# Reordering the first steps and the tail of an embedding, interaction-network and top-MLP kernel

## The chip, the cores and the metric

The kernel runs on one core of one Trainium2 chip. The metric is device time in microseconds (us) of one execution, the median of several runs. A profiled execution stands beside it; its span is counted from the first to the last recorded instruction, and all times of trace rows are microseconds from the span's start. Engines: PE is TensorE (PEld its weight loads), DVE VectorE, ACT ScalarE, POOL GpSimd, SP SyncE. SPq and ACTq mark the DMA issues of SP and ACT.

## The reference

512 samples, 39 embedding tables of width 32, a compressed interaction network of three layers with 200 units each, then a small MLP. Cut to what matters:

```python
e = jnp.stack([tbl_f[ids[:, f]] for f in range(39)], axis=1)        # x: 512 x 39 x 32
hidden = x
for i in range(3):
    z = jnp.einsum('bmd,bnd->bmnd', x, hidden).reshape(B, -1, D)
    cur = relu(jnp.einsum('bcd,co->bod', z, Ws[i]) + bs[i][None, :, None])
    if i != 2: hidden, direct = cur[:, :100, :], cur[:, 100:, :]
    else:      direct = cur
    finals.append(direct)
z = jnp.sum(jnp.concatenate(finals, axis=1), axis=-1)                # 512 x 400
h = jnp.concatenate([z, dense_ctx], axis=1)                          # 512 x 416
h = relu(h @ W_top1 + b_top1); h = relu(h @ W_top2 + b_top2); y = h @ W_top3
```

All of it is float32. The three layers are nearly the whole work.

## The kernel before

**Blocks and phases.** The work is cut into 64 blocks: four chunks of 128 samples, and in each chunk 16 pairs of embedding dimensions. A block passes through three phases on PE: B (layer 0), A (layer 1) and C (layer 2). They are staggered: step i of the main loop runs B of block i+3, A of block i and C of block i-1. So three B phases (called B -3, B -2 and B -1 after their step) run alone first; step 0 has B and A, and step 64 has C alone. Below, "B 1" or "A 0" is a phase by its step.

**Granules.** A phase is a row of granules (3 in B, 11 in A and in C), each up to three weight tiles. For a granule DVE multiplies x with the hidden rows (`product`, L682), ACT rounds the product to a high part (`high_part`, L529), POOL or DVE makes the low part (`low_part`, L476 and L728; DVE takes the six offsets in `DVE_LOW`, L42), and PE multiplies both parts with the weights (`granule`, L811). z has 6 slots, so DVE and ACT can be up to six granules ahead of PE. Offsets 0 to 24 number the granules of a step: 0 to 2 are B, 3 to 13 A, 14 to 24 C.

**Evacuation.** After a phase: ACT copies the low half of the sum out (`copy_low`, L573), DVE adds it (`add_halves`, L740), ACT takes the first 100 units (`take_hidden`, L583), DVE transposes them (`turn_hidden`, L769) and adds the other units to `pooled` (`pool_direct`, L748). PE may reuse an accumulator only after that. The transposed hidden goes to DRAM in four DMAs (`store_hidden`, L370, on SP) and comes back spread over partitions in pairs (`load_pair`, L382). `turn_hidden` waits until the store of the evacuation before has landed, since there is one `hidden_transposed`. The tables in L42 to L47 say at which offset each engine does its share, and `EARLY_EVAC`, `EARLY_USER` and `EARLY_ACC` (L90 to L93) give other places and accumulators for the first phases.

**x.** POOL gathers 39 rows per sample of a chunk (L468). DVE transposes x in four sub-chunks per chunk (`turn_x`, L670), each of which waits for the DMA stores of the one before; sixteen small DMAs store a sub-chunk (`store_x`, L321). A sub-chunk holds the x of four blocks. `turn_at` (L76) says where DVE does it. x is loaded per phase by `load_shifted` (for B) and `repeat_x` (for A and C).

**Order.** Every engine runs its own instruction list in order, written out by these loops. SP's list is L424 to L462: one wait in it holds back all that stand behind.

```python
EARLY_EVAC = {("B", -3): (-1, QB), ("B", -2): (0, QB), ("B", -1): (0, QB + 2), ("A", 0): (1, QB + 2)}
```

Here QB is 3 and QA is 11, so (-1, QB) is step -1, offset 3.

**Tail.** After the last C phase PE transposes `pooled` (16 matmuls, L851), ACT copies the result into `ht` (L627), and PE runs the MLP: 16 matmuls for the first layer (L858), 8 for the second (L863), 2 for the last (L868).

## Time and profile before

| | us |
|---|---|
| median of 3 runs | 2733.21 (2732.79 to 2733.59) |
| profiled execution, its own time | 2733.22 |
| its span | 2731.1 |
| PE busy | 2634.4 (96%) |
| POOL busy | 2152.6 (79%) |
| DVE busy | 1967.7 (72%) |
| ACT busy | 1534.5 (56%) |

Read the table as follows. The span is the part that the trace shows; the 2.1 us between it and the execution's own time lie before the first and behind the last recorded instruction. PE is busy for all but about 97 us of the span. Busy shares are averages over a start, a long regular middle and a tail, so they don't say which engine sets the pace in each.

### The profile page before, as it was taken

To read this page: it belongs to the slowest core of one execution; us is meant where nothing else is said; L and a number is where in the kernel's file an instruction comes from. 1 tells how busy PE (TensorE), PEld (TensorE's weight loads), DVE (VectorE), ACT (ScalarE), POOL (GpSimd) and SP (SyncE) were. 2 spreads that over 40 slices of the span, in tenths; PEclk is the share of its full clock that TensorE was granted. 3 is DMA by queue.
4 is the path that set the end of the run, shared out by engine and by line. 5 is a ranking of instruction groups with operands and counts; after the bars stand their busy time and mean duration, and the time that the engine had idled before them with its cause. 6 is when DMAs were issued, how large, how long until landed. Compare 5 with 4: busy or idle time off the path is not lost.

```text
span 2731.1 us, 50351 instructions
## 1 busy us (share of the span) xinstructions
PE 2634.4 (96%) x17756; PEld 2614.5 (96%) x17756; DVE 1967.7 (72%) x2729; ACT 1534.5 (56%) x2286; POOL 2152.6 (79%) x1376
## 2 busy tenths in 40 slices
PE   1699999999999999999999999999999999999998
PEld 1689999999999999999999999999999999999996
DVE  3477777777777777777777777777777777777773
ACT  4355555555555555555655555555555555555552
POOL 5588888877888888877888888887877877777772
PEclk9899999999999999999999999999999999999999
DMA  4443443444444444444444344444444434434340
GB/s 156 116 138 111 128 131 109 131 124 128 131 125 122 118 129 122 117 126 128 128 129 129 110 130 128 115 125 125 129 125 127 123 113 126 129 109 128 101 114 23
DMA packets 331216, 331.39 MB, mean 121 GB/s; under 512 B 197180, under 2 KB 223025, under 8 KB 330855
## 3 DMA queue, kind: packets, MB, share of 16 engines
q1 hardware_dynamic: 324275, 325.41, 41.6%
q0 software_dynamic: 4992, 2.57, 0.6%
q8 instruction: 139, 2.28, 0.3%
q14 instruction: 114, 0.93, 0.1%
q10 hardware_dynamic: 1696, 0.20, 0.0%
HBM read 307.07 MB, written 20.97 MB: 120 GB/s over the span
## 4 chain that ended last, share of the span: by engine, by line
PE 93%; POOL 2%; SPq 1%; issue 1%; DMA 1%; DVE 0%; ACT 0%; ACTq 0%; DVEq 0%; POOLq 0%
PE acc_C L829 27%; PE acc_A L829 26%; PE acc_C L837 16%; PE acc_A L837 15%; PE acc_B L829 5%; PE acc_B L837 3%; POOL x_gathered L468 1%; POOL z_low L484 1%; SPq L325 0%; DMA x_repeated<-x_transposed_dram 0%; DMA hidden_dram_B<-hidden_transposed 0%; PE acc_C L858 0%; SPq L399 0%; PE acc_B L863 0%; PE x_spread L858 0%
## 5 line engine op out<-in xcount | busy, mean ns | idle before, releaser
L484 POOL TENSOR_TENSOR z_low<-z_full,z_high 128x768 fp32r<-128x768 f32 (+3 forms) x1216 | 2003.2, 1673 | 510.7 <-ACT z_high L537 505.2
L537 ACT ACTIVATE z_high<-z_full 128x768 fp32r<-128x768 f32 (+3 forms) x1216 | 937.5, 776 | 662.8 <-PE acc_A L837 214.6
L724 DVE TENSOR_TENSOR z_full<-x_spread,hidden_repeated 128x768 f32<-128x768 f32 x896 | 824.0, 949 | 204.3 <-issue 179.1
L829 PE MATMUL acc_C<-weights,z_high 128*128 128x400 f32 (+1 forms) x3996 | 858.2, 348 | 11.0 <-ACT z_high L537 6.9
L829 PE MATMUL acc_A<-weights,z_high 128*128 128x400 f32 x3968 | 848.5, 347 | 13.6 <-DVE pooled L766 11.3
L829 PEld LDWEIGHTS acc_C<-weights,z_high 128*128 128x128 f32 (+1 forms) x3996 | 687.0, 190 | 11.5 <-DVE pooled L766 4.2
L829 PEld LDWEIGHTS acc_A<-weights,z_high 128*128 128x128 f32 x3968 | 679.6, 190 | 14.0 <-DVE pooled L766 11.5
L837 PEld LDWEIGHTS acc_C<-weights,z_low 128*128 128x128 f32 (+1 forms) x3996 | 552.2, 191 | 0.8 <-POOL z_low L484 0.8
L837 PE MATMUL acc_C<-weights,z_low 128*128 128x200 f32 (+1 forms) x3996 | 550.2, 271 | 0.2 <-POOL z_low L484 0.2
L837 PEld LDWEIGHTS acc_A<-weights,z_low 128*128 128x128 f32 x3968 | 545.4, 191 | 5.0 <-POOL z_low L484 3.7
L837 PE MATMUL acc_A<-weights,z_low 128*128 128x200 f32 x3968 | 545.1, 271 | 2.4 <-POOL z_low L484 2.4
L537 ACT ACTIVATE z_high<-acc_B 128x768 fp32r<-128x768 f32 x384 | 311.6, 811 | 344.9 <-DVE acc_B L724 178.5
L737 DVE TENSOR_TENSOR z_low<-acc_B,z_high 128x768 fp32r<-128x768 f32 x384 | 366.6, 955 | 158.7 <-ACT z_high L537 157.7
L724 DVE TENSOR_TENSOR acc_B<-x_spread,hidden_repeated 128x768 f32<-128x768 f32 x384 | 371.1, 966 | 55.7 <-DMA hidden_repeated<-hidden_dram_A 9.1
L829 PE MATMUL acc_B<-weights,z_high 118*128 118x400 f32 x868 | 191.7, 348 | 4.7 <-ACT z_high L537 3.1
L570 ACT ACTIVATE x_spread<-x_repeated 128x512 f32<-128x512 f32 x256 | 152.1, 595 | 43.4 <-DVE acc_B L724 36.1
L468 POOL DMA_INDIRECT x_gathered<-tbl,idx x156 | 149.1, 956 | 32.0 <-issue 23.0
L829 PEld LDWEIGHTS acc_B<-weights,z_high 118*128 118x128 f32 x868 | 147.1, 191 | 5.4 <-issue 3.6
L746 DVE TENSOR_TENSOR acc_C<-acc_C,low_half 128x400 f32<-128x400 f32 x66 | 38.5, 583 | 157.6 <-ACT low_half L581 157.6
L703 DVE TENSOR_TENSOR z_full<-x_shifted,x_spread 118x768 f32<-118x768 f32 x186 | 132.8, 769 | 18.0 <-DMA x_shifted<-x_transposed_dram 16.2
L837 PEld LDWEIGHTS acc_B<-weights,z_low 117*128 117x128 f32 x868 | 124.1, 191 | 1.7 <-POOL z_low L484 1.5
L837 PE MATMUL acc_B<-weights,z_low 117*128 117x200 f32 x868 | 124.5, 271 | 0.5 <-POOL z_low L484 0.5
(81 smaller groups left out, 586.7 us busy)
## 6 DMA issues: line engine op xcount, KB each, us to landing
hidden_repeated<-hidden_dram_B SPq DMA_DIRECT2D x320, 240.0 KB
hidden_repeated<-hidden_dram_A SPq DMA_DIRECT2D x320, 240.0 KB
x_shifted<-x_transposed_dram SPq DMA_DIRECT2D x61, 819.0 KB
x_repeated<-x_transposed_dram SPq DMA_DIRECT2D x128, 360.0 KB
hidden_dram_A<-hidden_transposed SPq DMA_DIRECT2D x256, 32.0 KB
hidden_dram_B<-hidden_transposed SPq DMA_DIRECT2D x254, 32.0 KB
x_repeated<-x_transposed_dram SPq DMA_DIRECT2D x128, 60.0 KB
x_three_times<-x_transposed_dram SPq DMA_DIRECT2D x62, 117.0 KB
```

Of the source, the lines that this page charges most:

```text
L468: pool.indirect_dma_start(xg[:, f, :], None, tables[f], bass.IndirectOffsetOnAxis(idx[:, c, f:f + 1], 0)).then_inc(gathered_early if f < E ...
L484: pool.tensor_tensor(zl[0:k, s, 0:n, :], full_of(*key)[0:k, 0:n, :], zh[0:k, s, 0:n, :].bitcast(f32), ALU.subtract).then_inc(low_pool, 1)
L537: act.activation(zh[0:k, s, 0:n, :], full_of(*key)[0:k, 0:n, :], ACT.Copy).then_inc(zh_done, 1)
L570: act.activation(xps[:, 2 * bank:2 * bank + 2, :], xb[:, s, 2 * bank:2 * bank + 2, :], ACT.Copy).then_inc(x_spread, 1)
L703: dve.tensor_tensor(zf[0:K0 + 1, s, 0:n, :], shifted[0:K0 + 1, TG * q:TG * q + n, :], xps[0:K0 + 1, 0, :].unsqueeze(1).to_broadcast([K0 + ...
L724: dve.tensor_tensor(full_of(*key), xps[:, 0:J, :], hr[:, k % HR_SLOTS, q % 2, :].unsqueeze(1).to_broadcast([P, J, COLS]), ALU.mult).then_i ...
L737: dve.tensor_tensor(zl[0:k, s, 0:n, :], full_of(*key)[0:k, 0:n, :], zh[0:k, s, 0:n, :].bitcast(f32), ALU.subtract).then_inc(low_dve, 1)
L746: dve.tensor_tensor(total, total, low_sb[:, :, :], ALU.add).then_inc(sum_done, 1)
L829: pe.matmul(halves[:, e, 0:2 * UNITS], zh[0:k_high, s, u, e * P:(e + 1) * P], weights[0:k_high, w, :], start=(q == 0 and u == 0), stop=False)
L837: last = pe.matmul(halves[:, e, UNITS:2 * UNITS], zl[0:k_low, s, u, e * P:(e + 1) * P], weights[0:k_low, w, 0:UNITS], start=False, stop=(l ...
```

## The change

It rewrites the schedule of the start and of the tail, and moves one kind of DMA for the whole run.

- `turn_at`: sub-chunk 1 of x is transposed right behind the products of B -3 instead of in A 0, sub-chunk 2 in A 1 instead of at offset 14 of step 0, sub-chunk 3 in step 2 instead of step 1. `fetch_at`: the gathers of chunk 1 begin in step 2 instead of step 1.
- `EARLY_EVAC`: B -3 and B -2 are evacuated a step earlier, A 0 one offset earlier.
- SP's list of the start is written out by hand: the x loads of the four first B phases in a row, then a quarter of sub-chunk 1's x stores, half of the hidden store of B -3, another quarter, and so on.
- All hidden stores except four DMAs of the two first ones move from SP to ACT, in every step: four issues at offset 13 (B) and four at offset 24 (A).
- The last phase C 64 uses the accumulator of A, and C 63 is evacuated at offset 16 of step 64, behind two granules of C 64. All but the last chunk's part of `pooled` for the two C quarters, and all of the other quarters, are transposed on PE inside C 64, behind the granule at offset 22. Four of the sixteen first-layer matmuls run while C 64 is evacuated.
- `ht` lives in `x_repeated` instead of `hidden_repeated`.

```diff
-        return [(-4, 0), (0, 4), (0, 14), (1, 4)][n]
+        return [(-4, 0), (-AHEAD, QB), (1, 4), (2, 4)][n]
...
-        return 1 + f // 4, (4, 10, 16, 22)[f % 4]
+        return 2 + (f + 1) // 4, (4, 10, 16, 22)[(f + 1) % 4]
...
-EARLY_EVAC = {("B", -3): (-1, QB), ("B", -2): (0, QB), ("B", -1): (0, QB + 2), ("A", 0): (1, QB + 2)}
+STORE_AT = {"B": 13, "A": 24}
+EARLY_EVAC = {("B", -3): (-2, QB), ("B", -2): (-1, QB), ("B", -1): (0, QB + 2), ("A", 0): (1, QB + 1),
+              ("C", BLOCKS - 1): (BLOCKS, QB + QA + 2)}
+EARLY_STORE = {("B", -3): (-2, QB), ("B", -2): (-1, QB), ("B", -1): (0, QB + 4), ("A", 0): (1, QB + 3)}
+SHARED_STORE = (("B", -3), ("B", -2))
+EARLY_USER = {("B", -1): ("B", -3), ("B", 0): ("B", -2), ("C", 1): ("B", 0), ("C", BLOCKS): ("A", BLOCKS - 1)}
+EARLY_ACC = {("B", -3): "B", ("B", -2): "C", ("B", -1): "B", ("B", 0): "C", ("C", BLOCKS): "A"}
...
+            load_shifted(-3)
+            load_shifted(-2)
+            load_shifted(-1)
+            load_shifted(0)
+            store_x(1, (0,))
+            store_shared("B", -3)
+            store_x(1, (1,))
+            repeat_x("A", 0)
+            load_pair("A", 0, 0)
+            store_shared("B", -2)
+            for p in range(1, 4):
+                load_pair("A", 0, p)
+            load_extra("A", 0)
+            load_pair("A", 0, 4)
+            store_x(1, (2, 3))
...
+            def store_hidden(kind, i):
+
+                act.wait_ge(hidden_turned, HIDDEN[kind, i])
+                for dst, src in hidden_quarters(kind, i, range(2 if (kind, i) in SHARED_STORE else 0, 4)):
+                    act.dma_start(dst, src).then_inc(hidden_stored, 16)
...
+                        if exists(kind, j) and EARLY_STORE.get((kind, j), (j, STORE_AT[kind])) == (i, o):
+                            store_hidden(kind, j)
...
+                    if (i, o) == (BLOCKS, max(DVE_LOW)):
+
+                        pe.wait_ge(pooled_done, PHASE["C", BLOCKS - 1])
+                        for k in range(4):
+                            turn_sums(k, range(CHUNKS if k < 2 else CHUNKS - 1))
...
+            for m in range(2):
+                first_top(m, range(2))
             pe.wait_ge(pooled_done, len(PHASE))
```

The order of the instructions shows it at four places.

DVE, the first phases, before (B -2 reads from `hidden_repeated`, B -1 from `x_repeated`, B 0 from `x_shifted`):

```order
L703 TENSOR_TENSOR z_full<-hidden_repeated,x_spread 118x768 x2
L703 TENSOR_TENSOR z_full<-hidden_repeated,x_spread 118x256
L703 TENSOR_TENSOR z_full<-x_repeated,x_spread 118x768 x2
L703 TENSOR_TENSOR z_full<-x_repeated,x_spread 118x256
L800 MEMSET x_repeated 128x2x256
L746 TENSOR_TENSOR acc_B<-acc_B,low_half 128x2x200
L777 STREAM_TRANSPOSE hidden_transposed<-hidden_taken_out 128x256
L762 SCALAR_TENSOR_TENSOR pooled<-acc_B,pooled 128x100
L766 SCALAR_TENSOR_TENSOR pooled<-acc_B,pooled 128x100
```

and in the change:

```order
L701 STREAM_TRANSPOSE x_transposed<-x_gathered 128x512
L725 TENSOR_TENSOR z_full<-hidden_repeated,x_spread 118x768 x2
L725 TENSOR_TENSOR z_full<-hidden_repeated,x_spread 118x256
L768 TENSOR_TENSOR acc_B<-acc_B,low_half 128x2x200
L799 STREAM_TRANSPOSE hidden_transposed<-hidden_taken_out 128x256
L784 SCALAR_TENSOR_TENSOR pooled<-acc_B,pooled 128x100
L788 SCALAR_TENSOR_TENSOR pooled<-acc_B,pooled 128x100
L725 TENSOR_TENSOR z_full<-x_repeated,x_spread 118x768 x2
L725 TENSOR_TENSOR z_full<-x_repeated,x_spread 118x256
L822 MEMSET x_repeated 128x2x256
```

The evacuation of B -3 (acc_B) has moved from behind the products of B -1 to before them, and the transpose of x's sub-chunk 1 stands ahead of B -2.

SP, what follows the loads of A 0's hidden pairs, before (the eight `hidden_dram_B` stores are those of B -2 and B -1, the sixteen `x_transposed_dram` stores sub-chunk 1):

```order
L399 DMA hidden_repeated<-hidden_dram_B 120x1x512
L402 DMA hidden_repeated<-hidden_dram_B 8x512
L376 DMA hidden_dram_B<-hidden_transposed 64x4x32 x8
L325 DMA x_transposed_dram<-x_transposed 32x4x32 x16
L340 DMA x_three_times<-x_transposed_dram 117x1x256
L344 DMA x_shifted<-x_transposed_dram 117x1x1792
```

and in the change:

```order
L404 DMA hidden_repeated<-hidden_dram_B 120x1x512
L407 DMA hidden_repeated<-hidden_dram_B 8x512
L332 DMA x_transposed_dram<-x_transposed 32x4x32 x8
L347 DMA x_three_times<-x_transposed_dram 117x1x256
L351 DMA x_shifted<-x_transposed_dram 117x1x1792
```

The hidden stores are gone from there (two halves stand earlier on SP, the rest on ACT), and only half of the x stores is left in front of the load of B 1's x.

ACT, around offset 13 of every step, before:

```order
L591 ACTIVATE hidden_taken_out<-acc_B 128x2x100
L537 ACTIVATE z_high<-z_full 128x768
L570 ACTIVATE x_spread<-x_repeated 128x512
L537 ACTIVATE z_high<-acc_B 128x768
L570 ACTIVATE x_spread<-x_repeated 128x512
L537 ACTIVATE z_high<-z_full 128x256
```

and in the change:

```order
L604 ACTIVATE hidden_taken_out<-acc_B 128x2x100
L550 ACTIVATE z_high<-z_full 128x768
L583 ACTIVATE x_spread<-x_repeated 128x512
L550 ACTIVATE z_high<-acc_B 128x768
L610 DMA hidden_dram_B<-hidden_transposed 64x4x32 x4
L583 ACTIVATE x_spread<-x_repeated 128x512
L550 ACTIVATE z_high<-z_full 128x256
```

Four DMA issues have come in ahead of the second half of C's x spread, for which the first product of the C phase waits.

PE, the end, before:

```order
L829 MATMUL acc_C<-weights,z_high 128x400 x2
L837 MATMUL acc_C<-weights,z_low 128x200 x2
L851 MATMUL acc_B<-ident,pooled 100x128 x8
L851 MATMUL acc_A<-ident,pooled 100x128 x8
L858 MATMUL acc_C<-hidden_repeated,x_gathered 128x512 x8
L858 MATMUL x_spread<-hidden_repeated,x_gathered 128x512 x8
```

and in the change:

```order
L866 MATMUL acc_B<-ident,pooled 100x128 x8
L866 MATMUL acc_C<-ident,pooled 100x128 x6
L851 MATMUL acc_A<-weights,z_high 128x400 x6
L859 MATMUL acc_A<-weights,z_low 128x200 x6
L851 MATMUL acc_A<-weights,z_high 128x400 x2
L859 MATMUL acc_A<-weights,z_low 128x200 x2
L872 MATMUL x_spread<-x_repeated,x_gathered 128x512 x4
L866 MATMUL acc_C<-ident,pooled 100x128 x2
L872 MATMUL acc_A<-x_repeated,x_gathered 128x512 x4
L872 MATMUL x_spread<-x_repeated,x_gathered 128x512 x4
L872 MATMUL acc_A<-x_repeated,x_gathered 128x512 x4
```

Fourteen of the sixteen transposes stand inside the last phase, and four first-layer matmuls stand ahead of the last two transposes.

## Rows read from the trace of the kernel before

**Rows 1.** Waits of PE in the whole run (who for whom: us, times, longest)

```profile
PE acc_A L829 <- DVE pooled L766: 11.3, 1, 11.3
PE acc_C L829 <- ACT z_high L537: 6.9, 2, 3.8
```

**Rows 2.** Windows: the start, the next 65 us, the middle of the run

```profile
core 0: us, PE busy (x) PEld busy (x) DVE busy (x) ACT busy (x) POOL busy (x), PEclk, DMA share, GB/s
59.00:140.00 81.00, 54.29 (x290) 50.75 (x291) 34.18 (x54) 27.39 (x47) 43.13 (x28) 0.87 0.44 120
140.00:205.00 65.00, 62.94 (x412) 60.70 (x411) 47.61 (x65) 36.89 (x55) 53.49 (x36) 0.98 0.52 145
205.00:2672.00 2467.00, 2467.00 (x16836) 2466.99 (x16835) 1845.17 (x2564) 1424.70 (x2127) 2008.90 (x1265) 1.00 0.43 123
```

**Rows 3.** Timeline, ACT, start (start, us, line, operation, [idle before, releaser])

```profile
73.58 2.02 ACT L537 ACTIVATE z_high<-z_full 118x768 fp32r<-118x768 f32 x3 [5.12 <-DVE z_full L703]
...
79.58 0.49 ACT L581 ACTIVATE low_half<-acc_B 128x400 f32<-128x400 f32 x1
...
85.17 0.60 ACT L570 ACTIVATE x_spread<-x_repeated 128x512 f32<-128x512 f32 x1 [1.45 <-DMA x_repeated<-x_transposed_dram]
```

**Rows 4.** Timeline, PE, start: first granules of B 0, B 1, A 1, C 1

```profile
90.44 2.37 PE L829 MATMUL acc_C<-weights,z_high 118*128 118x400 f32 x6 [4.07 <-DVE pooled L766]
...
121.99 1.91 PE L829 MATMUL acc_B<-weights,z_high 118*128 118x400 f32 x6 [3.10 <-ACT z_high L537]
...
139.37 2.37 PE L829 MATMUL acc_A<-weights,z_high 128*128 128x400 f32 x6 [11.31 <-DVE pooled L766]
...
159.30 1.28 PE L829 MATMUL acc_C<-weights,z_high 128*128 128x400 f32 x6
```

**Rows 5.** Timeline, DVE, start

```profile
100.16 0.45 DVE L777 STREAM_TRANSPOSE hidden_transposed<-hidden_taken_out 128x256 f32<-128x256 f32 x1 [5.16 <-DMA hidden_dram_B<-hidden_transposed]
...
120.02 2.15 DVE L703 TENSOR_TENSOR z_full<-x_shifted,x_spread 118x768 f32<-118x768 f32 x3 [5.09 <-DMA x_shifted<-x_transposed_dram]
...
134.26 1.04 DVE L679 STREAM_TRANSPOSE x_transposed<-x_gathered 128x512 f32<-128x512 f32 x1 [8.18 <-DMA x_transposed_dram<-x_transposed]
```

**Rows 6.** Timeline, POOL, start: low parts of A 0 from its third granule

```profile
102.87 13.39 POOL L484 TENSOR_TENSOR z_low<-z_full,z_high 128x768 fp32r<-128x768 f32 x8 [6.96 <-ACT z_high L537]
```

**Rows 7.** Timeline, SP, start: stores of x, load of B 1's x

```profile
103.21 8.03 SPq L325 DMA_DIRECT2D x_transposed_dram<-x_transposed  x16
...
114.74 0.84 SPq L344 DMA_DIRECT2D x_shifted<-x_transposed_dram  x1
```

**Rows 8.** The tile hidden_transposed: ns min/median/max of a store's issue

```profile
L376 SPq DMA_DIRECT2D hidden_dram_A<-hidden_transposed x256: 606/611/1679, 138.9 to 2666.5; - x128
...
L605 ACTq DMA_DIRECT2D hidden_dram_B<-hidden_transposed x2: 586/644/703, 81.6 to 82.6; - x2
```

**Rows 9.** Timeline, ACT and PE, step in mid-run

```profile
1406.65 0.59 ACT L570 ACTIVATE x_spread<-x_repeated 128x512 f32<-128x512 f32 x1
...
1409.30 0.82 ACT L537 ACTIVATE z_high<-acc_B 128x768 fp32r<-128x768 f32 x1 [1.34 <-PE acc_A L837]
...
1416.66 1.28 PE L829 MATMUL acc_C<-weights,z_high 128*128 128x400 f32 x6
...
1434.85 1.27 PE L829 MATMUL acc_B<-weights,z_high 118*128 118x400 f32 x6
```

**Rows 10.** Timeline, PE, end of C 63, C 64 and tail

```profile
2676.24 0.36 PE L837 MATMUL acc_C<-weights,z_low 128*128 128x200 f32 x2
...
2680.43 2.34 PE L829 MATMUL acc_C<-weights,z_high 128*128 128x400 f32 x6 [3.82 <-ACT z_high L537]
...
2703.37 1.08 PE L851 MATMUL acc_B<-ident,pooled 128*100 128x128 f32 x8 [2.01 <-DVE pooled L766]
...
2713.20 7.03 PE L858 MATMUL x_spread<-hidden_repeated,x_gathered 104*128 104x512 f32 x16
...
2720.07 7.03 PE L863 MATMUL acc_B<-z_full,x_shifted 128*128 128x512 f32 x16
```

More of the change, by code:

```diff
@@ L368, in repeat_x, with store_shared @@
                              ).then_inc(xb_loaded[kind], 16)
-            def store_hidden(kind, i):
-                if not exists(kind, i):
-                    return
+            def store_shared(kind, i):
                 sp.wait_ge(hidden_turned, HIDDEN[kind, i])
-                for dst, src in hidden_quarters(kind, i, range(2 if (kind, i) == SHARED_STORE else 4)):
+                for dst, src in hidden_quarters(kind, i, range(2)):
                     sp.dma_start(dst, src).then_inc(hidden_stored, 16)
@@ L424, in _ @@
             store_x(0, range(2))
-            for i in range(-AHEAD, 1):
-                load_shifted(i)
-            for i in range(-AHEAD, BLOCKS + 1):
-                repeat_x("A", i + 1)
-                load_pair("A", i, 4)
-                for kind, j in EARLY_EVAC:
-                    if kind == "B" and EARLY_EVAC[kind, j][0] == i:
-                        store_hidden(kind, j)
+            load_shifted(-3)
[13 more added lines that the diff above has]
+            store_x(1, (2, 3))
+            for i in range(BLOCKS + 1):
+                if i:
+                    repeat_x("A", i + 1)
+                    load_pair("A", i, 4)
                 for p in range(4):
@@ L436, in _ @@
                         store_x(TURNS[i, 4], (p,))
-                if i >= 0:
-                    load_shifted(i + 1)
-                if ("B", i) not in EARLY_EVAC:
-                    store_hidden("B", i)
+                load_shifted(i + 1)
+                if i == 0:
+                    repeat_x("A", 1)
                 load_extra("C", i)
@@ L620, in _ @@
                         high_part(kind, i, q)
-            for k in range(4):
-                act.wait_ge(top_t, k + 1)
-                if k == 0:
-                    act.wait_ge(z_done, N_GRANULES)
-                act.activation(ht[0:HALF, k, :], turn_ps[k][0:HALF, :], ACT.Copy).then_inc(top_copied, 1)
+            for n, (k, c0, c1) in enumerate(LATE_COPIES):
+                act.wait_ge(top_t, len(EARLY_COPIES) + n + 1)
+                copy_sums(k, c0, c1)
             act.wait_ge(top_loaded, 6 * 16)
@@ L840, in granule, with turn_sums, first_top @@
                 last.then_inc(pe_used, 1)
+            def turn_sums(k, chunks):
+                for c in chunks:
+                    last = pe.matmul(turn_ps[k][0:HALF, c * P:(c + 1) * P], pooled[:, c, k * HALF:(k + 1) * HALF],
+                                     ident[:, :], start=True, stop=True, is_transpose=True)
+                last.then_inc(top_t, 1)
+            def first_top(m, ks):
+                for k in ks:
+                    last = pe.matmul(h1_ps[m], w1t[:, k, m * P:(m + 1) * P], ht[:, k, :], start=(k == 0), stop=(k == 3))
+                return last
             for i in range(-AHEAD, BLOCKS + 1):
@@ L846, in _ @@
                         granule(kind, i, q)
-            pe.wait_ge(pooled_done, len(PHASE))
-            for k in range(4):
-                for c in range(CHUNKS):
-                    last = pe.matmul(turn_ps[k][0:HALF, c * P:(c + 1) * P], pooled[:, c, k * HALF:(k + 1) * HALF],
-                                     ident[:, :], start=True, stop=True, is_transpose=True)
-                last.then_inc(top_t, 1)
-            pe.wait_ge(top_loaded, 6 * 16)
-            pe.wait_ge(top_copied, 4)
+                    if (i, o) == (BLOCKS, max(DVE_LOW)):
+                        pe.wait_ge(pooled_done, PHASE["C", BLOCKS - 1])
+                        for k in range(4):
+                            turn_sums(k, range(CHUNKS if k < 2 else CHUNKS - 1))
+            pe.wait_ge(top_loaded, 6 * 16)
+            pe.wait_ge(top_copied, 2)
+            for m in range(2):
+                first_top(m, range(2))
+            pe.wait_ge(pooled_done, len(PHASE))
+            for k in range(2, 4):
+                turn_sums(k, range(CHUNKS - 1, CHUNKS))
+            for m in range(2, 4):
+                first_top(m, range(2))
+            pe.wait_ge(top_copied, 6)
             for m in range(4):
-                for k in range(4):
-                    last = pe.matmul(h1_ps[m], w1t[:, k, m * P:(m + 1) * P], ht[:, k, :], start=(k == 0), stop=(k == 3))
-                last.then_inc(top_mm, 1)
+                first_top(m, range(2, 4)).then_inc(top_mm, 1)
             for k in range(4):
```

32 lines of the change are left out of this document (16 added, 16 removed).

## The prediction

> **What bounds the kernel now.** I first read who PE waited for. The long waits are few: 11.3 us once for `pooled`, and 6.9 us in two waits for high parts [rows 1]. The windows say where they lie. In the middle, 205 to 2672 us, PE is busy in all 2467.0 us at full clock, so nothing there can be won except on PE itself. In the first 81 us after 59 it is busy for 54.3 at a mean clock of 0.87, and in the next 65 us it lacks 2.1 us [rows 2]. The tail has one wait of 3.82 us ahead of C 64 and then the MLP [rows 10]. The change leaves PE's phases alone, so its worth lies in these two ends, and its danger in the middle, where each step now has eight more DMA issues on ACT.
>
> **Scale.** A phase of A or C takes 1434.85 - 1416.66 = 18.2 us [rows 9]: ten full granules of 1.76 and a third of one. B, two and two thirds of a granule less overlap, takes about 4.2.
>
> **The start, in order of time.** Until B -2 nothing moves except the transpose of sub-chunk 1 (1.04 us, as in [rows 5]), which fits into DVE's wait for B -2's x.
>
> *B -3's evacuation.* It begins with ACT's copy, at 79.58 now, and the store is issued at 81.6 [rows 3, 8]. It moves to behind B -2's high parts, which end at 73.58 + 2.02 = 75.6 [rows 3]. The store is issued at 77.5, two halves of two issues on ACT and on SP. ACT is held by it until 79.2 and only then spreads x for B -1, whose products come some 3 us later, at 79.7. PE doesn't lose by that: it can start B -1 at 81.6, and now it waits for an evacuation that begins at 79.58 and takes 2.4, so until 82.0.
>
> *B 0.* `repeat_x` for A 0 now waits for a memset behind B -1's products and so is issued 3 us later too; it lands just ahead of the spread at 85.17 now [rows 3], so I expect 88.2. ACT spreads it ahead of B 0's high parts, and PE begins B 0 at 89.6 (now 90.44 [rows 4]). That is nearly nothing, and the low clock that PE shows after this wait (six matmuls in 2.37 us against 1.28 [rows 4]) may stay.
>
> *A 0.* Here DVE waits 5.16 us for the landing of B -2's hidden store, which stands on SP behind A 0's loads [rows 5]. With that store issued near 85 to 87.5 the wait goes, and the third granule's low part starts at 97.7 instead of 102.87. From there POOL sets the pace, before and after: eight low parts, seven of them full, in 13.39 us, about 1.8 each [rows 6]. B -1's store on ACT, four issues of 0.65, costs up to 0.5 of it. A 0 now ends at 121.99 - 3.10 = 118.9 [rows 4]; after, at 113.9.
>
> *B 1.* PE waits 3.10 us for it, because its x is loaded behind sixteen x stores that SP issues from 103.21 in 8.03 us; the load goes out at 114.74 and its product runs at 120.02 [rows 4, 5, 7]. After the change eight stores are left, issued at 94 behind A 0's last pair and landed at 100.6; the load ends 4.4 us behind its issue at 106.9, ahead of the 111 at which DVE asks for it. So B 1 follows A 0 without a gap and at full clock: end at 118.1 instead of 139.37 - 11.31 = 128.1.
>
> *A 1.* DVE stands 8.18 us in `turn_x` until x stores have landed, with A 0's evacuation behind it, and PE waits 11.31 us for that; then the first granules run at half clock, and A 1 takes 159.30 - 139.37 = 19.9 us instead of 18.2 [rows 4, 5]. After the change the evacuation stands before the transpose and no store is outstanding. But something new is late: evacuation (2.4), transpose (1.04), the second product (0.95) and its high part (0.85) now follow A 0's end directly, and PE waits some 1.3 us for A 1's second granule. A 0's store then holds ACT for 2.6 to 3.3 us ahead of the fourth high part, at about 125.7. POOL has six full low parts behind it, 6 x 1.8 = 10.9, and PE ends 3.0 us behind the last: A 1 ends at about 140 instead of 159.3. **Gain so far 19.3 us.**
>
> *C 1 and step 2.* Of the 2.1 us that PE lacks up to 205 [rows 2] a part goes, because C 1's pairs are loaded with less in front; sub-chunk 3 moves there instead. I take 1.5 of it; the bounds are 2.1 and, if the moved stores make C 2's pairs late, a loss of 2.
>
> **The middle.** Per step, eight issues leave SP and come to ACT. One costs 0.61 us on SP; the only two on ACT took 0.59 and 0.70 [rows 8]. So a store holds ACT for 2.6 us, at most 3.3 with the gap seen between those two. At offset 13 it stands ahead of the x spread that C's first product waits for. That spread is at 1406.65, C's first high part ends at 1410.12, and PE needs it at 1416.66: a lead of 6.5 us [rows 9]. After the store 3.2 or more are left, and the lead grows again, since ACT and DVE need some 2.9 us for two granules and PE 3.5. At offset 24 there is a B phase of 4.2 us in between. Cost: 0. If the lead were gone, each microsecond of a store beyond it would be paid 62 times.
>
> **The tail.** Now from C 63's end at 2676.6 to the second layer's start at 2720.07: 43.5 us [rows 10]. After, added up on PE: two granules of C 64, whose parts are ready as they no longer stand behind C 63's evacuation, 3.5; a short wait for the third, 0.2; the other granules, 18.2 - 3.5 = 14.7, at full clock (now the first six matmuls take 2.34 us [rows 10]); fourteen transposes, of which eight take 1.08 [rows 10], 1.7; four first-layer matmuls at 7.03 / 8 = 0.86 start to start [rows 10], 3.4, under which C 64 is evacuated (2.2 us now); two transposes, 0.3; twelve matmuls, 10.3. Sum 34.1. **Gain 9.4.** Bounds: 8 if C 64's early parts are late, 10 if the transposes hide.
>
> **Sum.** 19.3 + 1.5 + 0 + 9.4 = 30.2. Against the profiled execution's own 2733.22 (its median neighbour is 2733.21, so no correction) that gives **2703.0 us**.
>
> **A rule against part of it.** DVE's 5.16 us wait ended with a landing, but the store had stood behind ten issues on SP before it went out [rows 5], so I book the issue order as the cause. The Trainium skill, "DMA: Bandwidth & Descriptors", section "Issuing engines are not separate DMA queues", says that issuing from several engines saves only the sequencer's issue time, which is usually small beside the transfer. By that rule the three early hidden stores would save only their issues and the start would stay bound by transfers, near 2715. That is the first rival, below, priced from rows.
>
> **The rivals.**
>
> *The transfers bound the start* (chance 0.12). The DMA engines' share was 0.44 from 59 to 140 us, and 0.52 in the 65 us behind it [rows 2]. If the small x stores, moved into the loads, delay these as much as the order saves, then only SP's issues are saved: three hidden stores of 2.6 and eight x stores of 0.5, 12 us less the 3 us by which B -1's products come later: 9. Time 2733.2 - 9 - 9.4 = 2714.8. Against it: a share under one half leaves room. For it: three of DVE's waits in the start end with a landing [rows 5].
>
> *The new lateness in A 1 doesn't show* (0.10). If ACT and POOL keep their lead there, A 1 ends near 137, the gain is 22.5 + 2 + 10, and the time 2698.7.
>
> *ACT becomes the bound in the middle* (0.03). The mechanism is the four issues at offset 13: it decides from a hold of 6.5 us on, 1.6 us per issue. One issue on SP took 1.68 [rows 8], so such durations exist, but the median is 0.61. At 2 us per issue a step would lose 1.5, 62 steps 93 us, and the time would be 2733.2 - 30.2 + 93 = 2796, slower than before.
>
> *The change doesn't do what it says* (0.02). A wait in SP's rewritten list, such as that for B -3's transposed hidden, could hold back the x loads behind it, and the start would gain nothing while the tail, delayed by as much, gives its 9 back: about 2732. The order shows the x loads ahead of that wait, which speaks against it.
>
> **How the numbers follow.** My forecast has 0.73, with a range of its own of 2699 to 2709: 4 us to either side from A 1 and step 2, and 2 more above for B 0. The range for 8 in 10 takes in the second rival and most of the first: 2698 to 2715. Within 0.2% (5.5 us, about what a measurement of this kernel can tell from no change) lies only the last rival, 0.02; slower by more than that is the third, 0.03; all else is faster, 0.95.
>
> **What would show it.** C 1's first matmul on PE at about 140 instead of 159.3; no wait of PE above 4 us behind B -3; DVE's waits of 5.16 and 8.18 gone; PE busy in all of 205 to 2650; ACT's stores of about 2.6 us per four; C 64 directly behind C 63 and some 34 us to the second layer. A gap of PE in every step ahead of C would prove me wrong, as would A 0 ending near 118.

## The result and the profile after

| | before | change |
|---|---|---|
| median, us | 2733.0 (2728.16 to 2733.59, 4 runs) | 2701.88 (2700.63 to 2703.2, 4 runs) |
| ratio | | 0.9891, 95% interval 0.9878 to 0.9903 |
| profiled execution, own time | 2733.22 | 2700.63 |
| its span | 2731.1 | 2698.8 |

The change is 31.1 us faster by the medians and 32.6 by the two profiled executions. The forecast was 2703.0, with 2698 to 2715 as its range.

The page of the kernel after, its head and its busy times (share of the span, number of instructions):

```profile
span 2698.8 us, 50352 instructions
## 1 busy us (share of the span) xinstructions
PE 2628.7 (97%) x17756; PEld 2606.7 (97%) x17756; DVE 1967.1 (73%) x2729; ACT 1533.1 (57%) x2288; POOL 2156.2 (80%) x1376
```

PE's busy time is 5.7 us shorter: it runs less of it at the low clock, and the other engines' busy time is the same within 4 us. The rest of the gain is waiting that has gone. The waits of PE in the whole run say how much is left of it (who for whom: us, times, longest):

```profile
PE acc_B L851 <- ACT z_high L550: 2.3, 2, 2.0
PE acc_A L859 <- POOL z_low L497: 1.5, 2, 0.9
PE acc_C L851 <- ACT z_high L550: 1.5, 1, 1.5
...
PE acc_A L851 <- DVE pooled L788: 0.3, 1, 0.3
```

The 11.3 us for `pooled` has become 0.3, and the longest wait behind the load of the first x is 2.0 us [rows 1]. The windows of the start, the next 65 us and the middle:

```profile
core 0: us, PE busy (x) PEld busy (x) DVE busy (x) ACT busy (x) POOL busy (x), PEclk, DMA share, GB/s
59.00:140.00 81.00, 74.00 (x437) 68.45 (x438) 49.70 (x75) 40.08 (x66) 59.40 (x37) 0.96 0.54 152
140.00:205.00 65.00, 63.28 (x420) 60.57 (x419) 48.77 (x69) 37.28 (x58) 51.04 (x33) 1.00 0.48 135
185.00:2650.00 2465.00, 2465.00 (x16823) 2464.99 (x16822) 1842.85 (x2562) 1423.31 (x2128) 2014.73 (x1268) 1.00 0.43 123
```

From 59 to 140 us PE is busy for 74.0 instead of 54.3 us, at a clock of 0.96 instead of 0.87; the middle is as full as it was [rows 2]. Now the start step by step. PE's timeline (start, us, line, operation, [idle before, releaser]):

```profile
79.90 1.63 PE L851 MATMUL acc_B<-weights,z_high 118*128 118x400 f32 x6 [1.97 <-ACT z_high L550]
...
83.12 2.25 PE L851 MATMUL acc_B<-weights,z_high 117*128 117x400 f32 x6
...
87.49 1.33 PE L851 MATMUL acc_C<-weights,z_high 118*128 118x400 f32 x6
...
92.25 1.27 PE L851 MATMUL acc_A<-weights,z_high 128*128 128x400 f32 x6
...
111.23 1.28 PE L851 MATMUL acc_B<-weights,z_high 118*128 118x400 f32 x6
...
115.98 1.36 PE L851 MATMUL acc_A<-weights,z_high 128*128 128x400 f32 x6 [0.34 <-DVE pooled L788]
...
118.71 1.35 PE L851 MATMUL acc_A<-weights,z_high 128*128 128x400 f32 x6 [0.71 <-ACT z_high L550]
...
136.38 1.28 PE L851 MATMUL acc_C<-weights,z_high 128*128 128x400 f32 x6
```

These are B -1, its second granule, B 0, A 0, B 1, A 1, its second granule and C 1. B 1 begins without a gap behind A 0, where PE waited 3.10 us before; A 1 waits 0.34 us instead of 11.31; C 1 begins at 136.38 instead of 159.30 [rows 4]. DVE's timeline at the places of its three long waits:

```profile
70.83 2.15 DVE L725 TENSOR_TENSOR z_full<-hidden_repeated,x_spread 118x768 f32<-118x768 f32 x3 [3.29 <-DMA hidden_repeated<-x_transposed_dram]
...
92.68 0.45 DVE L799 STREAM_TRANSPOSE hidden_transposed<-hidden_taken_out 128x256 f32<-128x256 f32 x1 [0.40 <-ACT hidden_taken_out L604]
...
108.52 2.15 DVE L725 TENSOR_TENSOR z_full<-x_shifted,x_spread 118x768 f32<-118x768 f32 x3 [2.14 <-ACT x_spread L565]
...
115.85 1.09 DVE L701 STREAM_TRANSPOSE x_transposed<-x_gathered 128x512 f32<-128x512 f32 x1
```

The wait of 5.16 us for a hidden store is 0.40 us for ACT now, the 8.18 us for x stores are gone, and B 1's product waits 2.14 us for ACT and not for a load [rows 5]. What is new in the middle stands on ACT (ACTq rows are its DMA issues):

```profile
1401.60 0.58 ACTq L610 DMA_DIRECT2D hidden_dram_A<-hidden_transposed  x1
1401.82 0.83 ACT L550 ACTIVATE z_high<-z_full 128x768 fp32r<-128x768 f32 x1
1402.21 2.44 ACTq L610 DMA_DIRECT2D hidden_dram_A<-hidden_transposed  x3
...
1423.46 0.59 ACTq L610 DMA_DIRECT2D hidden_dram_B<-hidden_transposed  x1
...
1424.08 2.15 ACTq L610 DMA_DIRECT2D hidden_dram_B<-hidden_transposed  x3
1426.33 0.60 ACT L583 ACTIVATE x_spread<-x_repeated 128x512 f32<-128x512 f32 x1 [1.93 <-issue]
```

A store is four issues in 2.8 to 3.0 us, and it keeps the next ACTIVATE waiting for about 2 us. The tail on PE: C 64, its third granule, the six transposes, the first and the second layer:

```profile
2653.65 1.28 PE L851 MATMUL acc_A<-weights,z_high 128*128 128x400 f32 x6
...
2657.55 1.35 PE L851 MATMUL acc_A<-weights,z_high 128*128 128x400 f32 x6 [0.21 <-ACT z_high L550]
...
2670.82 0.82 PE L866 MATMUL acc_C<-ident,pooled 128*100 128x128 f32 x6
...
2673.82 3.62 PE L872 MATMUL x_spread<-x_repeated,x_gathered 104*128 104x512 f32 x8
...
2687.79 7.03 PE L901 MATMUL acc_B<-z_full,x_shifted 128*128 128x512 f32 x16
```

C 63 ends at 2653.8 and C 64 begins at full clock right behind it. Before, PE waited 3.82 us there and ran the first matmuls at half clock [rows 10]. From C 63's end to the second layer it is 34.0 us instead of 43.5. What lies behind the second layer's start is 11.0 us in both.

### The profile page after: what moved, and what is told of

It is laid out like the page before. It is cut to its first block, busy times and chain, and to the rows that moved or that the text cites. A ratio compares the mean times of both kernels' runs of the same rounds, so it can differ in the third digit from the quotient of the medians.

```text
span 2698.8 us, 50352 instructions
## 1 busy us (share of the span) xinstructions
PE 2628.7 (97%) x17756; PEld 2606.7 (97%) x17756; DVE 1967.1 (73%) x2729; ACT 1533.1 (57%) x2288; POOL 2156.2 (80%) x1376
## 4 chain that ended last, share of the span: by engine, by line
PE 93%; POOL 4%; issue 2%; DMA 0%; SPq 0%; DVE 0%; ACTq 0%; ACT 0%; POOLq 0%; DVEq 0%
PE acc_C L851 26%; PE acc_A L851 26%; PE acc_C L859 15%; PE acc_A L859 15%; PE acc_B L851 6%; PE acc_B L859 3%; POOL z_low L497 2%; POOL x_gathered L481 1%; DMA hidden_repeated<-x_transposed_dram 0%; PE x_spread L872 0%; PE acc_B L901 0%; PE acc_A L872 0%; ACTq L540 0%; SPq L351 0%; DMA x_gathered<-tbl,idx 0%
## 5 line engine op out<-in xcount | busy, mean ns | idle before, releaser
L851 PE MATMUL acc_A<-weights,z_high 128*128 128x400 f32 x4030 | 860.9, 347 | 1.3 <-ACT z_high L550 0.9
L851 PE MATMUL acc_C<-weights,z_high 128*128 128x400 f32 (+1 forms) x3934 | 840.4, 347 | 1.5 <-ACT z_high L550 1.5
L851 PEld LDWEIGHTS acc_A<-weights,z_high 128*128 128x128 f32 x4030 | 689.3, 189 | 1.8 <-ACT z_high L550 1.3
L851 PEld LDWEIGHTS acc_C<-weights,z_high 128*128 128x128 f32 (+1 forms) x3934 | 672.5, 189 | 1.9 <-ACT z_high L550 1.9
L859 PEld LDWEIGHTS acc_A<-weights,z_low 128*128 128x128 f32 x4030 | 552.5, 190 | 5.3 <-POOL z_low L497 3.0
L859 PE MATMUL acc_A<-weights,z_low 128*128 128x200 f32 x4030 | 553.6, 271 | 1.5 <-POOL z_low L497 1.5
L859 PEld LDWEIGHTS acc_C<-weights,z_low 128*128 128x128 f32 (+1 forms) x3934 | 541.1, 190 | 3.0 <-POOL z_low L497 2.6
L859 PE MATMUL acc_C<-weights,z_low 128*128 128x200 f32 (+1 forms) x3934 | 540.1, 271 | 1.3 <-POOL z_low L497 1.3
```

Source lines behind the costliest of these rows:

```text
L851: pe.matmul(halves[:, e, 0:2 * UNITS], zh[0:k_high, s, u, e * P:(e + 1) * P], weights[0:k_high, w, :], start=(q == 0 and u == 0), stop=False)
L859: last = pe.matmul(halves[:, e, UNITS:2 * UNITS], zl[0:k_low, s, u, e * P:(e + 1) * P], weights[0:k_low, w, 0:UNITS], start=False, stop=(l ...
```

## The experiments

Times in the text are medians against runs of the kernel before on the same chip; the ratio with its interval is to that kernel. "The change" stands at 2701.88.

### The two ends apart

**Tail alone.** The change with the kernel before's `turn_at`, start and hidden stores:

```diff
-EARLY_EVAC = {("B", -3): (-2, QB), ("B", -2): (-1, QB), ("B", -1): (0, QB + 2), ("A", 0): (1, QB + 1),
+EARLY_EVAC = {("B", -3): (-1, QB), ("B", -2): (0, QB), ("B", -1): (0, QB + 2), ("A", 0): (1, QB + 2),
               ("C", BLOCKS - 1): (BLOCKS, QB + QA + 2)}
...
```

> The start and all hidden stores as before, the tail as in the change. My theory (start and tail add up, middle worth nothing): the tail's term alone, 9.4 us off the 2733 of before, so 2723 to 2725, and C 1's first matmul on PE still near 159. Rival (a tail that only gains because ACT and SP are rearranged in the middle): under 5 us.

Measured: 2722.29 against 2732.07, ratio 0.9968 (0.9955 to 0.9980): 9.8 us. In its list of PE's waits the one of the start is back:

```profile
PE acc_A L841 <- DVE pooled L778: 12.4, 1, 12.4
```

**Start alone** (and the stores on ACT), with the kernel before's tail:

```diff
-              ("C", BLOCKS - 1): (BLOCKS, QB + QA + 2)}
...
-EARLY_USER = {("B", -1): ("B", -3), ("B", 0): ("B", -2), ("C", 1): ("B", 0), ("C", BLOCKS): ("A", BLOCKS - 1)}
-EARLY_ACC = {("B", -3): "B", ("B", -2): "C", ("B", -1): "B", ("B", 0): "C", ("C", BLOCKS): "A"}
+EARLY_USER = {("B", -1): ("B", -3), ("B", 0): ("B", -2), ("C", 1): ("B", 0)}
+EARLY_ACC = {("B", -3): "B", ("B", -2): "C", ("B", -1): "B", ("B", 0): "C"}
```

> The start and the hidden stores as in the change, the tail as before. My theory: the time of the changed kernel plus the tail's 9.4, so 2710 to 2713, with C 1's first matmul on PE near 136 to 140 and the 3.8 us wait of PE ahead of C 64 back. Rival (transfers bind, the start is worth only some 9 us): 2721 or more.

Measured: 2711.7 against 2732.07, ratio 0.9928 (0.9912 to 0.9945): 20.4 us. C 1 began at 139.28, and the wait ahead of C 64 is back, 3.82 us:

```profile
2660.49 2.34 PE L849 MATMUL acc_C<-weights,z_high 128*128 128x400 f32 x6 [3.82 <-ACT z_high L549]
```

The two parts add up to 30.2 us, and the change gains 31.1. So they add, as far as runs can tell whose intervals are 7 and 9 us wide.

### Which part of the start

**The turns alone.** The kernel before with only the new places of sub-chunks 2 and 3 and of chunk 1's gathers:

```diff
-        return [(-4, 0), (0, 4), (0, 14), (1, 4)][n]
+        return [(-4, 0), (0, 4), (1, 4), (2, 4)][n]
...
-        return 1 + f // 4, (4, 10, 16, 22)[f % 4]
+        return 2 + (f + 1) // 4, (4, 10, 16, 22)[(f + 1) % 4]
```

> The kernel before with sub-chunks 2 and 3 of x transposed in steps 1 and 2 (and the gathers of chunk 1 from step 2) as in the change, nothing else. My theory: A 0's evacuation no longer stands behind a transpose that waits 8.2 us for stores, so PE's 11.3 us wait ahead of A 1 shrinks to about 2: 9 to 11 us off 2733, so 2722 to 2724. Rival (the hidden loads of A 1 on SP, interleaved with x stores, would bind next): under 5 us.

Measured: 2723.21 against 2732.07, ratio 0.9967 (0.9956 to 0.9979): 8.9 us. A 1 begins at 131.33 after 1.65 us of waiting instead of 11.31, while B 1 still waits (3.65 us) and C 1 begins at 149.58. DVE's 8.18 us for x stores are gone in its trace. So a transpose of x that stood in front of A 0's evacuation was close to half of the start (the gathers moved with it, and no run takes the two apart). The rest, some 11 us, lies in the issue order, the earlier evacuations and the earlier transpose of sub-chunk 1. Of these only the place of one store was tried by itself.

**One store back behind the loads.** B -2's hidden store entirely on SP, behind A 0's loads, where the kernel before has it:

```diff
+SP_STORE = ("B", -2)
...
-                for dst, src in hidden_quarters(kind, i, range(2)):
+                for dst, src in hidden_quarters(kind, i, range(4 if (kind, i) == SP_STORE else 2)):
...
             load_pair("A", 0, 0)
-            store_shared("B", -2)
             for p in range(1, 4):
                 load_pair("A", 0, p)
             load_extra("A", 0)
             load_pair("A", 0, 4)
+            store_shared("B", -2)
             store_x(1, (2, 3))
```

> The change with B -2's hidden store issued by SP behind A 0's loads, all four DMAs, as before had it. Theory (the place in the issue order was the cause of DVE's 5.2 us wait): the wait comes back, A 0's third granule is 4 to 5 us later, POOL sets the pace from there, so 3 to 5 us over the changed kernel. [...]

Measured: 2703.86, ratio 0.9899 (0.9882 to 0.9915), 2.0 us over the change, where I had said 3 to 5. The two intervals overlap, so the trace has to carry this one. DVE's wait is back:

```profile
95.43 0.45 DVE L800 STREAM_TRANSPOSE hidden_transposed<-hidden_taken_out 128x256 f32<-128x256 f32 x1 [3.51 <-DMA hidden_dram_B<-hidden_transposed]
```

The wait ends with a landing, and what made it long is the place in SP's list: in the change the store's four DMAs are issued from 82.81 to 85.68, here from 91.40 to 93.98, behind nine more issues and behind 1.8 us (88.30 to 90.06) in which SP's list waits for a product of DVE. The last of the four landed 1.4 us after its issue had ended. C 1 began at 139.68, 3.3 us later than in the change, in a run whose B -2 had begun 0.8 us earlier. So the stretch between the two is 4.1 us longer in this trace: the wait, and A 0's third granule at half clock behind it (2.37 us for its first six matmuls). In the medians 2.0 us are left. All four DMAs are SP's here, while in the change ACT issues two of them, so place and engine moved together. The Trainium skill, "DMA: Bandwidth & Descriptors", section "Issuing engines are not separate DMA queues", beside which the prediction set its first rival, says that issuing from several engines saves only the sequencer's issue time, and that this is usually small beside the transfer. This trace agrees that what counts is time in the issuing list. It differs on its size: the store went out 8.6 us later, against 1.4 us from the end of its last issue to the landing.

**Sub-chunk 2 transposed later.** The change with that transpose at offset 8 of step 1:

```diff
-        return [(-4, 0), (-AHEAD, QB), (1, 4), (2, 4)][n]
+        return [(-4, 0), (-AHEAD, QB), (1, 8), (2, 4)][n]
```

> The change with x's sub-chunk 2 transposed at offset 8 of step 1 instead of offset 4. In the change DVE makes A 0's evacuation, this transpose (1.04 us) and only then the second product of A 1, and PE waits 0.34 + 0.71 + 0.57 us there. Theory (the transpose is in that path): the waits shrink by about 1 us, 2700.5 to 2701.5, a gain at the edge of what five rounds can tell. Rival (the sub-chunk's stores come four offsets later and B 5's or C 2's x is late): a new wait of 1 us or more, 2702.5 or more. If neither: the same as the change within 0.5.

Measured: 2701.61 (2701.56 to 2701.82), ratio 0.9889 (0.9872 to 0.9905); 0.3 us from the change, which is no difference. Its trace shows no wait of PE in A 1 at all, and A 1 took 18.2 us instead of 20.4. But x for B -2 landed 2.1 us later in that execution:

```profile
72.98 2.15 DVE L726 TENSOR_TENSOR z_full<-hidden_repeated,x_spread 118x768 f32<-118x768 f32 x3 [4.79 <-DMA hidden_repeated<-x_transposed_dram]
```

From B -2's first matmul to C 1's it is 62.8 us (74.86 to 137.66) against 63.7 (72.71 to 136.38) in the change, and 63.5 to 64.3 in six other kernels of this series with the change's start. So some 0.9 us may be there, but this is one execution, in which B 0 ran at the low clock for part of the way and A 0 began 4.9 us later. The medians don't show it.

### The tail's order

C 63 evacuated at offset 6 of step 64 again, everything else of the tail as in the change:

```diff
-              ("C", BLOCKS - 1): (BLOCKS, QB + QA + 2)}
+}
```

> The change with C 63 evacuated at offset 6 of step 64 again, ahead of C 64's first product in DVE's and ACT's order; C 64 keeps A's accumulator. Theory (the order on DVE and ACT was the cause of PE's 3.8 us wait, not the accumulator): the wait of 3.8 and the 2.7 us of low clock behind it come back, 6 to 7 us over the changed kernel. Rival (the accumulator was the cause): within 1 us of it.

Measured: 2707.09, ratio 0.9912 (0.9895 to 0.9929), 5.2 us over the change, a little under the 6 to 7 expected. PE at C 64:

```profile
2656.76 2.34 PE L850 MATMUL acc_A<-weights,z_high 128*128 128x400 f32 x6 [3.82 <-ACT z_high L549]
```

That is the wait of before to the hundredth, with its half clock, although C 64 has its own accumulator here. So of the 9.5 us some five were the evacuation standing ahead of C 64's first parts on DVE and ACT. The other half is, by subtraction, the transposes and first-layer matmuls that now lie inside and under the last phase; no run leaves only these out.

### The stores on ACT

**Back on SP.** All regular hidden stores issued by SP, at the places in its list that they had, and no longer by ACT:

```diff
+            def store_late(kind, i):
+                if exists(kind, i) and (kind, i) not in EARLY_STORE:
+                    sp.wait_ge(hidden_turned, HIDDEN[kind, i])
+                    for dst, src in hidden_quarters(kind, i, range(4)):
+                        sp.dma_start(dst, src).then_inc(hidden_stored, 16)
...
```

> The change with the hidden stores of all regular steps (from B 1 and A 1 on) issued by SP again, where before had them; only the five early ones keep their places. My theory: no PE wait in the middle comes from either queue, so the time is that of the changed kernel within 2 us. Rival 1 (ACT's issues cost the middle something): faster by more than 3 us. Rival 2 (SP's list needs the relief, since x stores of sub-chunks 2 and 3 stand in it): slower by more than 3 us, with new PE waits before 205 us.

Measured: 2701.84 (2699.63 to 2703.1), ratio 0.9888 (0.9872 to 0.9905): the change's time. Eight issues per step on ACT cost nothing and win nothing that these runs could show.

**Doubled and tripled.** Each regular store is issued a second time on ACT, to scratch memory (and in the next kernel a third time). DVE's next transpose waits for the copies too:

```diff
+EXTRA = 1
...
+                    for copy in hidden_copy:
+                        rows = store_hidden_rows(copy[kind], block_of(kind, i))
+                        for pb in range(4):
+                            act.dma_start(rows[pb], hidden_t[32 * pb:32 * pb + 32, :, :, :]).then_inc(hidden_copied, 16)
```

> The change, with every regular hidden store issued twice on ACT: the four DMAs, then four more that write the same rows to a scratch tensor in DRAM (extra work, not in the reference; DVE's next transpose waits for them too). ACT is held by 8 x 0.65 = 5.2 us per store. Theory (a lead of 6.5 us at offset 13 that is won back until the next store): no cost, within 3 us of the changed kernel's 2702. Rival (the lead comes back too slowly between two stores, 0.3 us per granule, so that 5.2 us twice a step can't be won back): some 1 to 2 us per step, 2765 to 2830, with a PE wait in every step.

> The same with twelve issues per store, 7.8 us on ACT. Theory: 1.3 us beyond the lead of 6.5 at offset 13, so some 80 us over the changed kernel: 2780. Rival 1 (lead not won back): far more, ACT then has 23.4 + 15.7 = 39.1 us of work in a step of 40.4 and nearly no freedom, so 3 us or more per store, over 2900. Rival 2 (an issue doesn't hold ACT for its full time, because the high part ahead of it runs beside it, as at 1401.6 in the changed kernel's trace): no cost still.

Measured: 2914.03 with the stores doubled, ratio 1.0671 (1.0653 to 1.0689), and 3258.14 tripled, 1.1929 (1.1910 to 1.1949). My theory, that a lead of 6.5 us is won back after each store, fell. The rival, that the lead isn't won back, was right in kind: it had put the tripled store over 2900, but the doubled one at only 2765 to 2830. The copies' transfers are not the price: DVE's transpose waited for the landing of a copy in neither trace, and the DMA engines' share stays at 0.43 to 0.45. The doubled kernel on ACT, at offset 13:

```profile
1405.50 2.44 ACTq L616 DMA_DIRECT2D hidden_dram_B<-hidden_transposed  x3
1407.97 4.49 ACTq L621 DMA_DIRECT2D hidden_copy_0B<-hidden_transposed  x4
1412.56 0.60 ACT L589 ACTIVATE x_spread<-x_repeated 128x512 f32<-128x512 f32 x1 [6.44 <-issue]
```

Eight issues hold the spread for 6.44 us in this step, more than the mean of 5.0, because the second four took 4.49 us; their median at this place is 3.0 us. PE shows no gap at C's start behind this store. It waits at C's last granule (1.55 us at 1434.87), behind the store of offset 24. So the spread at offset 13, which I had watched, isn't where the price is paid. Over the whole middle all three phases are longer: A takes 19.5 us in the mean instead of 18.2, C 19.7 instead of 18.2, B 4.8 instead of 4.1.

**Which store, and how many.** Three kernels with four more issues per step than the change: all four at offset 13, all four at offset 24, or two at each. They are the doubled kernel with 'B' and 4 as shown here, 'A' and 4, and 'AB' and 2:

```diff
+COPY_KINDS = 'B'
+COPY_PARTS = 4
...
-                if HIDDEN[kind, i] > 5:
+                if (kind, i) in COPIED:
                     for copy in hidden_copy:
                         rows = store_hidden_rows(copy[kind], block_of(kind, i))
-                        for pb in range(4):
+                        for pb in range(COPY_PARTS):
```

> The change with only the B store (offset 13) issued twice, eight issues in a row; the store at offset 24 keeps its four. In the kernel with both doubled the step took 3.4 us more; its eight issues held ACT for about 7.1 us at offset 13 (1404.89 to 1412.46) and 5.5 us at 24, 12.6 together, so 9.2 were absorbed. Theory (one budget per step: DVE and ACT win the lead back only while C runs, at 2.94 us for two granules against PE's 3.52, so what is absorbed is a sum over both places): hold 7.1 + 2.7 = 9.8, 0.6 beyond 9.2, 62 times: some 35 us over the change, 2715 to 2760. Rival 1 (the place at 24 makes the loss: PE's listed wait of 1.55 us stands in C's last granule, behind the second store): here nearly nothing, under 2712. Rival 2 (each issue costs PE the same wherever it stands): half of 212, about 2808.

> The change with only the A store (offset 24) issued twice; the store at offset 13 keeps its four. Theory (one budget): hold 2.7 + 5.5 = 8.2, under 9.2: within 5 us of the change, 2700 to 2708. Rival 1 (the place at 24): nearly all of the 212 us, 2850 or more. Rival 2 (every issue the same): about 2808.

> The change with six issues in a row at both places (the first two quarters stored a second time, to scratch). Theory (one budget): hold about 4.3 + 4.0 = 8.3, under 9.2: within 5 us of the change, 2700 to 2708. If the loss is proportional to the issues added: half of 212, about 2808. A value between says that the budget is smaller than 9.2 and that part of the loss with eight comes from what the loss itself brings (a PE that waits at C's end and a POOL that is late in A).

| issues on ACT per step | us | ratio to before (95%) | over the change, per step (62) | ACT held, us per step |
|---|---|---|---|---|
| 0 | 2701.84 | 0.9888 (0.9872 to 0.9905) | 0.0 | 0 |
| 8 (the change) | 2701.88 | 0.9891 (0.9878 to 0.9903) | | 4.1 |
| 8 + 4 at offset 13 | 2743.06 | 1.0046 (1.0032 to 1.0061) | 0.66 | 6.9 |
| 8 + 4 at offset 24 | 2739.59 | 1.0032 (1.0021 to 1.0044) | 0.61 | 6.7 |
| 8 + 2 + 2 | 2746.37 | 1.0051 (1.0034 to 1.0068) | 0.72 | 7.1 |
| 16 | 2914.03 | 1.0671 (1.0653 to 1.0689) | 3.42 | 9.9 |
| 24 | 3258.14 | 1.1929 (1.1910 to 1.1949) | 8.97 | 15.4 |

Where the four stand makes hardly a difference (38 to 44 us over the change), so the place theory falls, and so does the one by which each issue costs the same wherever it stands (2808). The budget theory hit with four more at offset 13 (2715 to 2760) and missed with the two others, for which it had said 2700 to 2708. One budget per step fits in kind; its size was wrong. I had put the break-even at 9.2 us, from the span of the issues in one step of the doubled kernel, whose second four were slow.

The last column is ACT's idle time ahead of the ACTIVATE behind each store, two such waits per step. It comes from ACT's waits from 300 to 2600 us (us, times, longest), here with 16 issues and with 24:

```profile
ACT x_spread L589 <- issue: 520.2, 105, 6.9
...
ACT x_spread L589 <- issue: 714.3, 93, 9.5
```

Taken from the mean, the account closes: held time less the price is 6.3, 6.1, 6.4, 6.5 and 6.4 us in the five kernels that pay. So ACT can be held for about 6.4 us per step, and what goes beyond is paid in full, to within 0.2 us. This was fitted to the five runs afterwards and not forecast. The tripled kernel also ran at a mean clock of 0.94, whose share in its price wasn't separated.

How full the slots are can be read in the trace, from the time that ACT waits for PE to free a slot of z. ACT's waits from 300 to 2600 us (us, times, longest), before:

```profile
ACT z_high L537 <- PE acc_A L837: 361.7, 459, 1.3
ACT z_high L537 <- PE acc_C L837: 193.8, 216, 1.6
...
ACT z_high L537 <- PE acc_B L837: 68.3, 106, 1.2
```

after:

```profile
ACT z_high L550 <- PE acc_A L859: 156.7, 249, 1.3
ACT z_high L550 <- PE acc_C L859: 130.5, 145, 1.3
ACT x_spread L583 <- issue: 117.4, 58, 3.1
ACT x_spread L583 <- DVE z_full L725: 110.3, 54, 3.0
...
ACT z_high L550 <- PE acc_B L859: 67.6, 105, 0.9
```

and with six issues at both places:

```profile
ACT x_spread L592 <- issue: 377.3, 106, 5.0
...
ACT z_high L559 <- PE acc_A L876: 10.0, 15, 1.2
```

The stretch holds 56.9 steps of 40.4 us. Before, ACT waits for a free slot 623.8 us in it, 11.0 per step. In the change it is 354.8, so 6.2; with the stores back on SP 617.3 again. Two more issues at both places leave 17.6 us, 0.3 per step: the slots are hardly ever full any more, and the step is 0.7 us longer. The two `x_spread` rows are the hold behind the two stores (for the second the profile names a product of DVE that ended with the last issue). The change is as fast as the kernel with the stores on SP, but it has spent 4.1 of the 6.4 us. The wait for slots gives the direction and not the size: 6.2 us of it were left in the change, and only 2.3 us more of hold were free.

Why the lead is not simply won back shows, as far as it can be read, on POOL. Its low parts from C's last granule through B and A, in the change:

```profile
1405.77 8.76 POOL L497 TENSOR_TENSOR z_low<-z_full,z_high 128x256 fp32r<-128x256 f32 x6 [1.20 <-ACT z_high L550]
1414.69 0.96 POOL L481 DMA_INDIRECT x_gathered<-tbl,idx  x1 [0.16 <-issue]
1415.66 12.70 POOL L497 TENSOR_TENSOR z_low<-z_full,z_high 128x768 fp32r<-128x768 f32 x7
```

POOL has no pause here. It needs 1.81 us per granule (12.70 / 7) and 0.96 per gather against PE's 1.76, so in B and A the lead shrinks, and only C, where DVE makes five of the eleven low parts (in A it makes one), rebuilds it. Each store delays C's half of that loop or the start of POOL's half. With six issues at both places POOL's stretch begins at 1395.69 and PE begins B at 1398.66, a lead of 3.0 us; in the change it is 6.3 (1405.77 against 1412.05). It fits that with 12 issues most of the price is paid in A: 18.6 to 18.7 us in the mean instead of 18.2, with C and B each longer by at most 0.1. That POOL's half closes the loop is read from these traces; no kernel here took work off POOL, so it isn't shown by an experiment.

## Why the prediction was right

**Point by point**, in profiled time, term by term: predicted 19.3 + 1.5 + 0 + 9.4 = 30.2; measured 22.9 - 0.1 + 0 + 9.5 = 32.3, the difference of the spans.

- *Start, 19.3 predicted, 22.9 measured* (C 1 at 136.38 instead of about 140). Right in kind: no gap ahead of B 1, 0.34 us for `pooled`, DVE's waits of 5.16 and 8.18 us gone and B 1's x in time. Two sizes were off. B 0 began at 87.49, not 89.6, and A 0 ended at 111.2, not 113.9. Of that, 1.8 us is x for B -2, which DVE had at 70.83 instead of 72.59; the landing is not the change's doing, for the ten experiments with the same instructions up to there have it between 69.96 and 73.56. That part of the gain is luck of this execution. And A 1 took 20.4 us where I had counted 21.9: I let A 0's store hold ACT ahead of the fourth high part at about 125.7, while it was issued at 118.68. It held the third high part, for 1.82 us, and that one was done at 122.20, still before POOL asked for it at 122.34; so the hold never reached POOL, which made its low parts without a pause from 118.73. The lateness of the second granule came as forecast: 0.71 and, for its low part, 0.57 us, where I had said 1.3. B 0 also ran at full clock, which I had left open. Against these gains B 1 took 4.75 us instead of 4.2. And I counted ten issues ahead of B -2's store in the kernel before; the trace has nine between the transpose and the store.
- *C 1 and step 2, 1.5 predicted.* It isn't there: the gain at C 1 was 22.9 and at C 63's end 22.8. PE still lacks 1.7 us from 140 to 205, in waits for POOL, which the load order doesn't reach. That is the term that failed, inside its bounds of -2 and 2.1.
- *Middle, 0 predicted and measured*, but on a wrong ground. "After the store 3.2 or more are left, and the lead grows again" looks only at C's first product. It leaves out that POOL gives lead away in B and A. The rival with ACT as bound was said to decide from a hold of 6.5 us per store, 1.6 per issue. In truth about 6.4 us per step, 3.2 per store, are free, of which the change takes 4.1: four more issues, at either place, cost 0.6 to 0.7 us per step, and eight 3.4. The chance of 0.03 was too small for that margin.
- *Tail, 9.4 predicted, 9.5 measured.* From C 63's end 34.0 us against 34.1; the wait for the third granule 0.21 against 0.2.
- *Rivals.* The transfers don't bound the start: the DMA engines' share rose from 0.44 to 0.54 and the waits on landings shrank. That A 1's lateness doesn't show was wrong too, though its time, 2698.7, was not far; it got there by another path (and an A 1 that ends at 137 gives 22.3, not 22.5).

The number was better than its parts: 1.6 us too much in step 2 and 3.6 too little in the start, which cancel in part by chance. The mechanisms of start and tail were right; that of the middle was not, though its 0 was.

## What to carry to other kernels

When DMA issues move to a compute engine, don't price them by the one instruction behind them: add up the hold over a whole turn of the loop. How long that engine waits for free buffers per turn bounds what it may spend, but not all of it can be spent: 11.0 us of waiting stood for 6.4 us of free hold here. A change that costs nothing may have used up most of that. Only kernels with more of the same work showed the limit. In the start of a pipeline the place of a small store in an issue list can cost more than its transfer, and an evacuation that frees an accumulator belongs ahead of a transpose that only prepares later blocks (2.0 and 8.9 us here). The version that I would keep has the new start and tail with the regular stores on SP: same time, with the free hold of ACT untouched.

## What the hardware did that I had not expected

- An issue on ACT begins beside the ACTIVATE ahead of it: the issue at 1401.60 lies inside the spread that starts at 1401.49 (0.39 us), and the first of the three issues at 1402.21 begins while the ACTIVATE of 1401.82 runs until 1402.65. So a store of four holds the following ACTIVATE for about 2.0 us (1.93 at 1426.33, and 2.10 at 1404.75), less than the 2.8 to 3.0 that it spans.
- Eight in ten issues on ACT take between 0.58 and 0.89 us, but single ones took up to 2.1 us in the change and 2.5 in the doubled kernel. The row of four that took 4.49 us at offset 13 has one of 1.85 in it, while the median of such rows is 3.0 at offset 13 and 2.6 at offset 24. What stretched them wasn't tried.
- It doesn't take a long wait for the clock to fall. In the change it was 0.50 from 83.1 to 87.4 us, and B -1's second granule took 2.25 us for six matmuls instead of 1.28; the two waits of PE ahead of it were 1.46 and 1.97 us. With the transpose moved B -2 ran at half clock behind one wait of 3.68.
- The landing of the first loads varies by up to 3.6 us between profiled executions (69.96 to 73.56), more than the smallest effects looked for here.
